# One-hots by source moved to ScalarE and GpSimd in a graph kernel; most loads moved to SyncE

### What is the reference?

```python
h = relu(layernorm(x))
x_p, x_f = h[src], h[dst]
flow = relu(concat([concat([x_f, x_p, ea], 1), concat([x_p, x_f, ea], 1)], 0) @ Wf1 + bf1) @ Wf2 + bf2
total = segment_sum(flow, concat([dst, src]), 12500)
x = x + relu(total @ Wn1 + bn1) @ Wn2 + bn2
h = relu(layernorm(x))
x = x + segment_sum(h[dst], src, 12500)
```

### What was edited?

ScalarE makes the one-hots of tiles 0 and 1 of each group, in two steps: |n - key| for each tile, then relu(1 - that) for both at once. GpSimd makes those of tiles 2 and 3 (before 1 and 3). VectorE makes none; it signals each group's last add to TensorE by a semaphore, and it waits for the subtraction of the base before it starts the next group's adds. The record buffers go from two windows to four, and so does the body of the loop. SyncE issues the loads of three groups of a window and ScalarE those of the fourth; before it was two and two.

```diff
--- before.py
+++ after.py
@@ -52,7 +52,7 @@
 EA_PARTS = 8
 H3 = 3 * D
 SW = 4
-SC = 2
+SC = 4
 TW = -(-(-(-E // P)) // W)
 RING = 16
 RG = 8 * W
@@ -249,6 +249,8 @@
 
         s_oh = [ohd[:, 0, :, :], ohd[:, 1, :, :], oht[:, 0, :, :], oht[:, 1, :, :]]
         src_row = sb("src_row", [P, SC, W])
+        act_row = sb("act_row", [P, 2, W])
+        away = sb("away", [P, 2, 2, P])
         didx = sb("didx", [P, SW, W, 2], I32)
         h2g = ring_flat[:, LN_:LN_ + RING * W * D].rearrange("p (t f) -> p t f", f=D)
         assert LN_ + RING * W * D <= RG * P
@@ -278,7 +280,7 @@
         by_d_copied, ea_first, tail_written = sem("by_d_copied"), sem("ea_first"), sem("tail_written")
         tails_set = sem("tails_set")
         consts = sem("consts")
-        pool_own, dve_own, act_own = sem("pool_own"), sem("dve_own"), sem("act_own")
+        pool_own, dve_own = sem("pool_own"), sem("dve_own")
         rearranged = sem("rearranged")
         var_ready, std_ready, h_ready = sem("var_ready"), sem("std_ready"), sem("h_ready")
         hs_ready, hsT_ready, hT_ready, tab_ready = sem("hs_ready"), sem("hsT_ready"), sem("hT_ready"), sem("tab_ready")
@@ -302,7 +304,8 @@
         pre_ready, relu_ready, sum_ready, acc_done = sem("pre_ready"), sem("relu_ready"), sem("sum_ready"), sem("acc_done")
         pool_tick, act_tick, pe_tick, dve_tick = sem("pool_tick"), sem("act_tick"), sem("pe_tick"), sem("dve_tick")
         dve_d = sem("dve_d")
-        ld_srec = [sems(f"ld_srec{r}_", SC) for r in range(R)]
+        srec_in, hot_own = sems("srec_in", 2 * R), sem("act_hot_own")
+        ld_srec = [(ld_sd[r], ld_ea[r], srec_in[r], srec_in[R + r]) for r in range(R)]
         src_row_copied = sem("src_row_copied")
         src_rows_ready, phot_ready = sem("src_rows_ready"), sem("phot_ready")
         pair_ready, soh_ready, ssum_ready, dve_s = sem("pair_ready"), sem("soh_ready"), sem("ssum_ready"), sem("dve_s")
@@ -421,7 +424,7 @@
 
             def load_records(i, first, last):
                 for w in range(SC):
-                    for r in range(R // 2):
+                    for r in range(SP_LOADS):
                         at = four(sp, e0[0], (i * SC + w) * W + r * U, EP - W * P)
                         if not first:
                             sp.wait_ge(ssum_ready, (i * SC + w) * R + r + 1 - SC * R)
@@ -782,30 +785,52 @@
             act.wait_ge(tail_written, 32)
             act.wait_ge(sched_done, 2)
 
-            def load_records(i, w, first):
-                for r in range(R // 2, R):
-                    at = four(act, e0[0], (i * SC + w) * W + r * U, EP - W * P)
-                    if not first:
-                        act.wait_ge(ssum_ready, (i * SC + w) * R + r + 1 - SC * R)
-                        act.sem_inc(act_tick, 1)
-                    for u in range(U):
-                        act.dma_start(srec[w][:, r * U + u, :], records[bass.ds(at[u], P), :]).then_inc(ld_srec[r][w], 16)
-
-            def record_indices(i, first, last):
+            def load_records(i, w, r, first):
+                at = four(act, e0[0], (i * SC + w) * W + r * U, EP - W * P)
+                if not first:
+                    act.wait_ge(ssum_ready, (i * SC + w) * R + r + 1 - SC * R)
+                    act.sem_inc(act_tick, 1)
+                for u in range(U):
+                    act.dma_start(srec[w][:, r * U + u, :], records[bass.ds(at[u], P), :]).then_inc(ld_srec[r][w], 16)
+
+            def record_indices(i, w):
+                for r in range(R):
+                    act.wait_ge(ld_srec[r][w], LD_BASE[w] + 16 * U * (i + 1))
+                    act.sem_inc(act_tick, 1)
+                    nc.scalar.copy(pairs[:, bass.ds((i * SC + w) * W + r * U, U), :],
+                                   srec[w][:, r * U:(r + 1) * U, HID + 1:REC].bitcast(I32)).then_inc(pair_ready, 1)
+
+            hots = Chain(act, hot_own, act_tick)
+
+            def src_one_hots(i, first, last):
+                hots.n, hots.base = 0, i * SC * (R + 1)
                 for w in range(SC):
+                    if w < SC - 1:
+                        record_indices(i, w + 1)
+                    elif not last:
+                        record_indices(i + 1, 0)
+                    act.wait_ge(src_rows_ready, i * SC + w + 1)
+                    act.sem_inc(act_tick, 1)
+                    hots.step(nc.scalar.activation(act_row[:, w % 2, :], pairs[:, bass.ds((i * SC + w) * W, W), 0], ACT.Copy))
                     for r in range(R):
-                        act.wait_ge(ld_srec[r][w], 16 * U * (i + 1))
-                        act.sem_inc(act_tick, 1)
-                        nc.scalar.copy(pairs[:, bass.ds((i * SC + w) * W + r * U, U), :],
-                                       srec[w][:, r * U:(r + 1) * U, HID + 1:REC].bitcast(I32)).then_inc(pair_ready, 1)
-                    if w > 0:
-                        if not last:
-                            load_records(i + 1, w - 1, False)
-                    elif not first:
-                        load_records(i, SC - 1, False)
+                        if not (first and w == 0):
+                            act.wait_ge(ssum_ready, (i * SC + w) * R + r + 1 - R)
+                            act.sem_inc(act_tick, 1)
+                        for u in range(2):
+                            ins = nc.scalar.activation(away[:, r % 2, u, :], iota128[:, :], ACT.Abs, bias=act_row[:, w % 2, r * U + u:r * U + u + 1], scale=-1.0)
+                        hots.step(ins)
+                        nc.scalar.activation(s_oh[r][:, 0:2, :], away[:, r % 2, :, :], ACT.Relu, bias=ones[:, 0:1], scale=-1.0).then_inc(soh_ready, 1)
+                        if r >= SP_LOADS:
+                            if w > 0:
+                                if not last:
+                                    load_records(i + 1, w - 1, r, False)
+                            elif not first:
+                                load_records(i, SC - 1, r, False)
             for w in range(SC):
-                load_records(0, w, True)
-            rounds_of(act, NI // SC, record_indices)
+                for r in range(SP_LOADS, R):
+                    load_records(0, w, r, True)
+            record_indices(0, 0)
+            rounds_of(act, NI // SC, src_one_hots)
 
 
             act.wait_ge(acc_done, NI * R)
@@ -1010,10 +1035,13 @@
                 for w in range(SC):
                     for r in range(R):
                         v = (i * SC + w) * R + r + 1
-                        pe.wait_ge(ld_srec[r][w], 16 * U * (i + 1))
+                        pe.wait_ge(ld_srec[r][w], LD_BASE[w] + 16 * U * (i + 1))
                         pe.sem_inc(pe_tick, 1)
                         pe.wait_ge(soh_ready, v)
                         pe.sem_inc(pe_tick, 1)
+                        if not (first and w == 0):
+                            pe.wait_ge(acc_done, NI * R + v - R)
+                            pe.sem_inc(pe_tick, 1)
                         pe.wait_ge(phot_ready, v)
                         pe.sem_inc(pe_tick, 1)
                         for u in range(U):
@@ -1324,13 +1352,6 @@
                 dve.sem_inc(dve_tick, 1)
                 return schain.link(nc.vector.tensor_tensor(pairs[:, cols, 0], pairs[:, cols, 0], base_row[0][:, cols], ALU.subtract))
 
-            def src_row_one_hot(i, w, r, u):
-
-                col = bass.ds((i * SC + w) * W + r * U + u, 1)
-                ins = nc.vector.tensor_scalar(s_oh[r][:, u, :], iota128[:, :], pairs[:, col, 0], None, ALU.is_equal)
-                if u == DVE_HOT[-1]:
-                    ins.then_inc(soh_ready, 1)
-
             def records_summed(i, first, last):
 
                 schain.n = 0
@@ -1341,19 +1362,20 @@
                         v = (i * SC + w) * R + r + 1
                         window = (i, w) if r < R - AHEAD else (i, w + 1) if w < SC - 1 else None if last else (i + 1, 0)
                         later = (r + AHEAD) % R
-                        rows_ = src_rows(*window) if window and later == 0 else None
+                        if window and later == 0:
+                            rows_ = src_rows(*window)
+                            schain.wait(rows_)
+                            dve.sem_inc(src_rows_ready, 1)
                         for u in range(U):
                             if added is not None:
                                 schain.wait(added)
+                                if u == 0:
+                                    dve.sem_inc(acc_done, 1)
                             if u == 0:
                                 dve.wait_ge(ssum_ready, v)
                             added = schain.link(add_step(srcT, at[r * U:(r + 1) * U], s_bank[r][0:ACC, :], P, u))
-                            if window and u in DVE_HOT:
-                                if u == 0 and rows_ is not None:
-                                    schain.wait(rows_)
-                                    dve.sem_inc(src_rows_ready, 1)
-                                src_row_one_hot(*window, later, u)
```

(8 more changed lines are left out.)

### What does the profiler show before the change?

One profiled execution on the slowest core, in us unless ns is written; L12 is line 12 of the kernel. 1 busy time (PEld: TensorE's weight loads), 2 busy tenths in 40 slices (PEclk: granted clock), 3 DMA queues, 4 the chain that ended last, 5 costly groups with the idle time before them and its releaser, 6 DMA issues. The chain is left out here.

```text
span 9183.7 us, 126787 instructions
## 1 busy us (share of the span) xinstructions
PE 4434.8 (48%) x23195; PEld 3971.8 (43%) x23196; DVE 3308.1 (36%) x15347; ACT 1141.9 (12%) x3040; POOL 5215.3 (57%) x5768
## 2 busy tenths in 40 slices
PE   3455555555555555555555557666630332333335
PEld 3444444444444444444444446555520332333335
DVE  4333333333333333333333335666620322222224
ACT  2111111111111111111111112000000000000000
POOL 2555555555555555555555554555537566666663
PEclk8666666666666666666666667777755555555555
DMA  4111111111111111111111110333311011111111
GB/s 125 33 34 32 33 32 32 32 32 31 32 32 32 31 32 32 32 31 32 32 32 31 32 31 18 65 63 63 58 14 14 10 12 12 12 12 12 12 12 13
DMA packets 1134337, 290.41 MB, mean 32 GB/s; under 512 B 1017742, under 2 KB 1083661, under 8 KB 1133478
## 3 DMA queue, kind: packets, MB, share of 16 engines
q0 software_dynamic: 153824, 183.68, 8.1%
q1 hardware_dynamic: 860102, 63.26, 6.8%
q10 hardware_dynamic: 120192, 41.53, 2.0%
HBM read 223.49 MB, written 82.32 MB: 33 GB/s over the span
## 5 line engine op out<-in xcount | busy, mean ns | idle before, releaser
L623 POOL DMA_INDIRECT records<-rec,pos x1664 | 1646.7, 990 | 1931.0 <-DVE pos L1276 1433.4
L678 POOL DMA_INDIRECT ring<-h_rows,didx x1568 | 1492.6, 952 | 928.8 <-issue 474.4
L613 POOL DMA_INDIRECT ring<-t_rows,sidx x1568 | 1530.5, 976 | 483.1 <-issue 478.5
L953 PE MATMUL bank<-ring,ident 128*128 x3328 | 1093.6, 431 | 766.4 <-ACT cmb L748 643.3
L953 PEld LDWEIGHTS bank<-ring,ident 128*128 128x128 f32 x3328 | 880.9, 324 | 808.8 <-issue 798.4
L954 PE MATMUL bank<-w,cmb 113*128 113x128 f32 x3328 | 1019.0, 408 | 0.0
L1270 DVE TENSOR_TENSOR prod<-bank,q_row 128x392 f32<-128x392 f32 x416 | 235.7, 567 | 2088.6 <-remote 1905.0
L936 PE MATMUL bank<-oht,h 128*96 128x128 bf16 x1664 | 285.8, 303 | 1337.0 <-ACT oht L742 926.1
L1261 DVE TENSOR_TENSOR xs<-xs,bank 128x32 f32 x1664 | 304.6, 183 | 1666.3 <-remote 1224.8
L1261 DVE TENSOR_TENSOR acc<-acc,bank 128x65 f32 x1664 | 366.1, 220 | 1463.5 <-remote 1022.3
L954 PEld LDWEIGHTS bank<-w,cmb 113*128 113x128 f32 x3328 | 882.7, 324 | 0.0
(11 more groups left out here) (203 smaller groups left out, 6616.8 us busy)
## 6 DMA issues: line engine op xcount, KB each, us to landing
h<-records SPq DMA_DIRECT2D x832, 33.5 KB, 1.8
h<-records ACTq DMA_DIRECT2D x832, 33.5 KB, 1.8
rec_i<-by_d_sd SPq DMA_DIRECT2D x1664, 1.0 KB
cmb<-by_d_ea SPq DMA_DIRECT2D x1664, 8.0 KB
records<-rec,pos POOLq DMA_INDIRECT x1664
ring<-t_rows,sidx POOLq DMA_INDIRECT x1568
ring<-h_rows,didx POOLq DMA_INDIRECT x1568
by_d_ea<-in_ea ACTq DMA_DIRECT2D x8, 1579.0 KB, 25.1
```

What stands on the lines that cost most here:

```text
L613: nc.gpsimd.indirect_dma_start(out=ring[:, m * W + r * U + u, :], out_offset=None, in_=t2_rows, in_offset=bass.IndirectOffsetOnAxis(ap=sid ...
L623: nc.gpsimd.indirect_dma_start(out=records, out_offset=bass.IndirectOffsetOnAxis(ap=pos[:, r, u:u + 1].bitcast(U32), axis=0), in_=rec[:, r ...
L678: nc.gpsimd.indirect_dma_start(out=h2g[:, w * W + t, :], out_offset=None, in_=h2_rows, in_offset=bass.IndirectOffsetOnAxis(ap=didx[:, k, t ...
L953: nc.tensor.matmul(p, ident[:, :], ring[:, bass.ds(at[u], 1), :].rearrange("p a c -> p (a c)"), start=True, stop=False)
```

### What were the times without the change?

| | before |
|---|---|
| three runs, median (lowest, highest) | 9173.83 us (9154.9, 9179.4) |
| profiled execution, span | 9185.35 us, 9183.7 us |
| PE, PEld busy | 4434.8, 3971.8 us |
| DVE, ACT, POOL busy | 3308.1, 1141.9, 5215.3 us |
| sums by source | about 5700 to 6620 us of the span |

### What happened to the run time?

Slower: a run takes 0.52% more time than it did.

The changed kernel takes 9220.68 us (median of nine runs, 9213.31 to 9246.07) against 9177.85 us (ten runs, 9154.9 to 9187.98): 42.8 us more, ratio 1.0052 with a 95% interval of 1.0041 to 1.0063. It is slower by half a per cent.

The account below looks back on a forecast made before the run. It took VectorE's chain of dependent adds as the bound: +0.25 for the wait, about +0.1 for signals, 0.19 back from loop edges, +0.15 us x 104 windows, about +15 us. Forecast 9185 us, range 9090 to 9285.

Parts of the forecast that it names:

- The reading of who sets the pace: Sums-by-source stage: VectorE's chain of dependent adds is the bound, 0.42 to 0.43 us from add to add.
- The sum: Sums-by-source stage: changes on VectorE's path add up to +0.15 us a window, times 104 windows about +15 us.
- signal of the last add, four times: VectorE, each window: acc_done costs four signals, about +0.1 us.
- wait for the subtraction: VectorE, each window: the row subtraction is now waited for before the next add, +0.25 us.
- half as many loop edges, and the rest: VectorE, window's start: half as many loop edges give back (1.96 - 1.20) / 4 = 0.19 us a window.
- the 8.7 us a window: Sums-by-source stage before the change: a group of four adds about 2.2 us, a window about 8.7, 905 in all.
- VectorE's one-hots were free: VectorE's add chain: one-hots fill its latency (0.42 us with one between adds, 0.43 without), so removing them takes almost nothing.
- the hole at the window's start is the load of the registers: VectorE between windows: holes of 1.20 us and to 6014.27 are 16 register loads and the loop's edge, not PE.
- the strongest way to the other side: Window's start: hole is a real wait for PE behind late one-hots; 7.8 us a window, 94 us less, 9080 us.
- ScalarE's load: ScalarE, each window: new work 4.9 us, four loads 1.83 to 2.4, waits and signals about 1.6: 8.3 to 8.9 us.
- a tie with VectorE: Sums-by-source stage: ScalarE's 8.3 to 8.9 us a window was taken as level with VectorE's.

### Why the range held the time, and which term was too small

The forecast was 9185 us, in a range of 9090 to 9285, with faster, same and slower about equally likely; the kernel took 9220.68 us, 42.8 more than before. The reading of who sets the pace was right. The sum was too small, 15 us for about 41 in the stage. The range is 195 us wide, over four times the change, so that it held says little for the sum.

**The main cause.** The stage is bound by VectorE's chain of dependent adds, and the change made that chain longer. Each window has 16 adds in four groups. The new signal of a group's last add, given ahead of the next group's first add, cost 0.335 us a window, the wait for the base's subtraction ahead of an add 0.26. Over 104 windows these are 35 and 27 us. With the signal given behind the next add the ratio to the kernel before fell from 1.0052 to 1.0007, with the wait put back behind the add to 1.0021, with both to 0.9987 (0.9976 to 0.9998). With a quarter of ScalarE's and half of GpSimd's one-hot work left out instead, it stayed at 1.0049.

**The sum by terms**, per window of 16 adds, from the pitch of the windows in the timelines (17.48 us for two before, 36.47 us for four after):

| term | forecast | measured |
|---|---|---|
| signal of the last add, four times | +0.10 | +0.335 |
| wait for the subtraction | +0.25 | +0.26 |
| half as many loop edges, and the rest | -0.19 | -0.22 |
| sum | +0.15 | +0.38 |
| times 104 windows | +15 us | +39 us |
| start of the stage, once | 0 | +4.8 us |

The third term is what is left over: 9.12 - 0.335 - 0.26 = 8.52 us against 8.74. The edge alone gives (1.96 - 1.20) / 2 - (2.09 - 1.29) / 4 = 0.18 by the holes; that leaves little for the deeper record buffers and the loads' new split, and no run looked at these or at the edge by itself. The pitches are those of the steady windows between 6000 and 6160 us. Over the whole stage the first and last add are 36.0 us further apart than before (941.6, before 905.7).

The start, from the clear to the first add, grew by 4.8 us (24.4, before 19.6), and the sum had nothing for it. The traces show what stands there: TensorE's first matmul waits for ScalarE's first one-hot, which stands behind ScalarE's index copies of two windows instead of one. With the signal, the wait or both put back it is still 24.0 to 24.3 us, and 23.7 with part of the helpers' work left out; no experiment changed the start alone.

Two smaller slips: the 8.7 us a window is right (8.73 measured) but does not follow from the count it was taken from, since 900 us over 1,553 adds would be 9.3 us for sixteen; the adds begin only at 5752.5 us. And 9174 plus 15 is 9189, not the 9185 that was forecast.

**The term that was mis-sized** is the signal. The forecast gave each signal 0.025 us, 0.10 for the four of a window, and they took 0.335. The trace has the signal itself at 21 ns. But the add behind it was held up by 0.08 to 0.10 us each time (gaps of 0.23 became 0.33). Only the order was changed in the experiment, and the gap went back to 0.23. The records of VectorE's queue show where the time lies. Without the signal, the next register instruction carries the wait for the add and begins 39 ns after the add ends. With it, the signal begins at those 39 ns, takes 21, and the register instruction begins 75 ns after the signal's end: 96 ns in all. What fills the 75 ns is not shown. The Trainium skill's page "Perfetto Trace Analysis", section "DVE / Act Engine Instruction (TENSOR_ADD, Activation, etc)", says that an instruction is pushed into a wait queue and the sequencer goes on to decode the next one. That fits: with the signal behind the add its record lies within the add's own 282 ns, and it cost nothing. No run here looks into that queue.

**That VectorE's one-hots were free** was right. With one of the two left out of the kernel before, the time fell by 0.1%; if they stood on the path it would have been 1.3%. Between the end of one add and the start of the next there are 0.14 us, and the one-hot's record reaches over this gap into both adds (in the kernel before, 6010.01 to 6010.32 us, between adds that end at 6010.09 and begin at 6010.24). So taking them away bought next to nothing, and what was put in to make it possible stood on the path.

**That the hole at the window's start is the load of the registers** was right, and the profile's attribution is wrong there: it names TensorE. The load is 1.10 us on VectorE's queue in both kernels, and where it was left out of every second window the gap went from 1.27 to 0.23 us. With it falls the strongest way to the other side, that the hole was a wait for late one-hots and that the time would come down to 9080 us.

**ScalarE's load** was estimated at 8.3 to 8.9 us a window and is 8.43. By the shapes it was off in both directions: Abs took 388 ns and Relu 508 where I had 290 and 400, but the instructions overlap (two Abs in a row took 0.68 us) and the own waits took less. I had a tie with VectorE; it is not one, since the chain got longer. ScalarE waited up to 1.15 us a window for VectorE, and with both helpers lightened the ratio stayed at 1.0049. It is probably the next limit when VectorE is made faster: with signal and wait both put back the mean pitch stopped at 8.59 us where the two gains would give 8.50, and with the registers loaded for every second window only, a much shorter chain, it stopped at 8.57. No run lightened ScalarE in these kernels.

### What carries over to other kernels?

An engine with a chain of dependent instructions can have room in the chain's latency. Work that stood there was all but free here, and taking it away gained next to nothing. What cost time was whatever stood between the wait for one link and the issue of the next: a signal, a second wait, a register instruction. So put a signal or a second wait behind the issue of the next link. Before work is moved off an engine that sets the pace, leave one piece of it out and time it; and look at the engine's own queue, because register loads and register instructions are in no busy time, and here the hole that they made was put down to TensorE.

### What did the runs show of the hardware?

- A load of 16 registers on VectorE's queue took 1.10 us, and the adds behind it began 1.27 us after the last one ended. The profile named TensorE as what the engine waited for, but without the load the gap was 0.23 us. A load of four registers on ScalarE's queue took 0.31 us.
- A register instruction of 57 ns ahead of each dependent add cost its whole length and more: with it four adds took 1.56 us, without it 1.23, so 0.11 us for each step.
- A one-hot of 285 ns between two dependent adds cost next to nothing (median pitch 0.426 us with it and without), while a signal of 21 ns ahead of an add cost 0.08 to 0.10 us.
